# Clean-up between stages, target records read in place, hats' product on GpSimd, and four looked-up tiles in the move pass

### What does this kernel compute?

```python
h = relu(layernorm(x)); x = x + segment_sum(h[dst], src)             # plain
h = relu(layernorm(x)); x = x + spline(h, edge_index, edge_attr)     # spline net:
#   h1 = elu(spline_conv(ones, basis(pseudo), stn1))    125 knots, trilinear weights
#   h2 = elu(spline_conv(h1, basis(pseudo), stn2))      64 wide
#   t  = elu(h2 @ stn3) @ stn4                          3 values a node
#   new_pseudo = clip(pseudo + t[col] - t[row], 0, 1)
#   out = spline_conv(x, basis(new_pseudo), conv)       32 wide
h = relu(layernorm(x)); x = x + segment_sum(h[src] * e[:, None], dst)
h = relu(layernorm(x)); x = x + elu(gru(gat(h, src, dst), h))        # 4 heads, softmax by dst
```

### What does the change do?

The preparation by target is removed: the two passes by target and the attention pass read the sorted records as they lie, with a small array of keep flags beside them, VectorE copies the gather indices out of them, and ScalarE of pass p2 writes the row of low numbers that the attention pass broadcasts. The small weights are loaded during the first sort. The sort's ScalarE hands over the next block numbers before it waits for old scatters. Two preparation stages get a second buffer between VectorE and ScalarE. The sums by block read four blocks an iteration, and SyncE and ScalarE read more of the 98 blocks, GpSimd fewer. Spreading by tile runs at the start of the pass that uses it. The hats' product of the knot pass moves from VectorE to GpSimd. The hidden state's transform runs beside the last sum by block. The move pass looks up four tiles a chunk instead of three, and its broadcast row holds bytes.

```diff
-HIGH = 3
+HIGH = 4
...
+                if by_partition:
+                    dve.drain()
+                    dve.tensor_scalar(tmp_i[:, :], raw[0][:, :], 7, None, ALU.logical_shift_right)
+                    dve.tensor_scalar(spread[:, 0:L], raw[0][:, :], float(NB), None, ALU.mult)
+                    dve.drain()
+                    dve.scalar_tensor_tensor(recs[:, :, 1], tmp_i[:, :], float(1 - NB * P), spread[:, 0:L], ALU.mult, ALU.add)
...
+                def take_blk(i, q):
+                    act.activation(step_blk[:, q], part(blk, i * 2 + q, SC), ACT.Copy).then_inc(step_taken[q], 1)
+
+                def body(i, last=False):
+                    gone = snap(act, i * (16 * SC))
                     for q in range(2):
-                        wait(act, step_placed[q], i)
-                        act.activation(step_blk[:, q], part(blk, i * 2 + q, SC), ACT.Copy).then_inc(step_taken[q], 1)
+                        if isinstance(i, int) and i == 0 and q == 0:
+                            take_blk(0, 0)
+                            take_blk(0, 1)
+                        elif not (last and q == 1):
+                            wait(act, step_placed[1 - q], snap(act, i + q))
+                            act.nop(nofuse=True)
+                            take_blk(i + q, 1 - q)
                         wait(act, scattered[q], gone)
                         act.activation(step_rec[:, q], part(recs, i * 2 + q, SC), ACT.Copy).then_inc(step_filled[q], 1)
                         if beside:
                             beside.scalar(act, i, q)
-                looped(act, SN // 2, body)
+                body(0)
+                with act.Fori(1, SN // 2 - 1) as i:
+                    body(i)
+                body(SN // 2 - 1, last=True)
...
+            @block.sync
+            def _(sp):
+                with nc.allow_non_contiguous_dma(reason="small transposed weights"):
+                    for dst, src in small_weights:
+                        sp.dma_start(dst, src).then_inc(weights_in, 16)
+                wait(sp, weights_in, 16 * len(small_weights))
+                if keep_rows is not None:
+                    sp.dma_start(keep_rows.rearrange("c p t -> p c t"), k["keep"][:, :].rearrange("p (c t) -> p c t", t=CH)).then_inc(kept, 16)
+                if beside:
                     beside.store(sp)
+                if keep_rows is not None:
+                    sp.wait_ge(kept, 16)
...
+R4 = dict(lo=0, col=1, w=2, step=WB, keep=CH * WB, words=CH * (WB + 1))
...
-        knots = ph.sb("knots", [P, PT * 3, 5])
+        knots2 = [ph.sb(f"knots{q}", [P, PT * 3, 5]) for q in range(2)]
...
-                        if q:
-                            dve.wait_ge(packed[0], i + 1)
-                        else:
-                            wait(dve, packed[1], i)
...
-def prepare_by_target(nc, k, rec, r4, lo_rows):
...
+                    if lo_rows is None:
+                        sp.dma_start(recs[:, q, :], at(rec, chunk(c, q, m))).then_inc(loaded[q], 16)
+                    else:
+                        wait(sp, lo_made[q], c(1, m - 1))
+                        sp.dma_start(recs[:, q, 0:CH * WB], at(rec[0], chunk(c, q, m))).then_inc(loaded[q], 16)
+                        sp.dma_start(recs[:, q, r["keep"]:], at(rec[1], chunk(c, q, m))).then_inc(loaded[q], 16)
...
+                def take_cols(c, q, m):
+                    dve.wait_ge(loaded[q], c(LOADED, m))
+                    wait(dve, gathered[q], c(GATHERED, m - 1))
+                    dve.tensor_copy(cols[:, q, :], recs[:, q, 0:CH * WB].rearrange("p (t w) -> p t w", w=WB)[:, :, r["col"]]).then_inc(indexed[q], 1)
...
+                def keep_lo(c, q, m):
+                    free, n = two_before(q, m)
+                    act.wait_ge(loaded[q], c(LOADED, m))
+                    wait(act, lo_stored[free], c(16, n))
+                    act.activation(lo[:, q % 2, :], recs[:, q, 0:CH * WB].rearrange("p (t w) -> p t w", w=WB)[:, :, r["lo"]], ACT.Copy)
+                    act.drain().then_inc(lo_made[q], 1)
+                    act.wait_ge(lo_made[q], c(1, m))
+                    act.dma_start(at(lo_pieces, chunk(c, q, m)), lo[:, q % 2, :]).then_inc(lo_stored[q], 16)
...
+                    v = hats(q)
+                    pool.tensor_tensor(bc[:, :], v[:, :, 1, :].unsqueeze(3).to_broadcast([P, CH, 5, 5]),
+                                       v[:, :, 2, :].unsqueeze(2).to_broadcast([P, CH, 5, 5]), ALU.mult)
                     pool.tensor_tensor(apart[:, q % 2], k["iota"][:, 0:P].unsqueeze(1).to_broadcast([P, HALF, P]),
                                        recs[:, q, o:o + HALF].unsqueeze(2).to_broadcast([P, HALF, P]), ALU.subtract).then_inc(parted[q], 1)
-                    pool.wait_ge(crossed[q], c(1, m))
+                    pool.drain()
...
-                stages(dve, [(0, cross), (2, chain)], DEEP)
+                stages(dve, [(2, chain)], DEEP)
...
+    AT_ONCE = 4
+    READ = 32 if len(results) == 1 else 36
...
+            with eng.Fori(n * READ // AT_ONCE, (n + 1) * READ // AT_ONCE) as i:
+                for j in range(AT_ONCE):
+                    row = eng.value_load(k["last"][0:1, bass.ds(i * AT_ONCE + j, 1)], min_val=0, max_val=LAST_ROW)
+                    for rows, (_, _, tile) in zip(by_row, results):
+                        eng.dma_start(tile[:, bass.ds(i * AT_ONCE + j, 1), :].rearrange("p b w -> p (b w)"), at(rows, row)).then_inc(got[n], 16)
...
+class ByTile:
+
+
+    PIECES, DEEP = T // P, 4
+
+    def __init__(self, ph, k, table, w, spread):
+        self.k, self.blocks = k, table.rearrange("(b p) w -> b (p w)", p=P)
+        self.rows = ph.sb("by_tile", [P, self.DEEP, P * w], BF16)
+        self.spread = spread.rearrange("(n p) w -> n p w", p=P)
+        self.got, self.stored = ph.ring("bt_got", self.DEEP), ph.ring("bt_stored", self.DEEP)
+
+    def gather(self, pool):
+        for n in range(self.PIECES):
+            r = n % self.DEEP
+            wait(pool, self.stored[r], 16 * (n // self.DEEP))
+            pool.indirect_dma_start(out=self.rows[:, r, :], out_offset=None, in_=self.blocks,
+                                    in_offset=bass.IndirectOffsetOnAxis(ap=self.k["tile_block"][:, n:n + 1], axis=0)
+                                    ).then_inc(self.got[r], 16)
+
+    def store(self, sp, pieces):
+        for n in pieces:
+            r = n % self.DEEP
+            sp.wait_ge(self.got[r], 16 * (n // self.DEEP + 1))
+            sp.dma_start(self.spread[n], self.rows[:, r, :]).then_inc(self.stored[r], 16)
+
+    def before_load(self, sp, c, q):
+
+        if isinstance(c.i, int) and c.i == 0:
+            self.store(sp, range(2 * q, min(2 * q + 2, self.PIECES)))
+            sp.wait_ge(self.stored[0], 16)
+        elif q == 0:
+            for r in range(self.DEEP):
+                sp.wait_ge(self.stored[r], 16 * len(range(r, self.PIECES, self.DEEP)))
...
-        turn = ph.sb("turn", [P, 4, P, TURN], BF16)
+        turn = ph.sb("turn", [P, 4, P, TURN], U8)
...
+        own_ps = picks[:, 0, NB * 3:NB * 3 + CH * 3 * W]
...
-                stages(dve, [(0, mask), (1, chain)])
+                stages(dve, [(0, take_cols), (1, mask), (2, chain)])
...
+    r4 = rec_dst.rearrange("(c p t) w -> c p (t w)", p=P, t=CH), keep_rows
...
+        small_weights = [
...
-        prepare_by_target(nc, by_dst, rec_dst, r4, lo_rows)
...
-            by_tile(nc, "bt", k, t_parts, 12, t_spread)
...
+                block_sums(nc, "bs6", by_dst, [(132, sums_att, sums)], gates_beside(k, hs_padded, early["hh_t"], gh))
...
-            transform(nc, "th", k, hs, D, hh_t[:, :], 3 * D, gh)
```

More of the change, by code:

```diff
@@ L16 @@
 BF16 = mybir.dt.bfloat16
+U8 = mybir.dt.uint8
 ALU = mybir.AluOpType
@@ L205, in _, with sort_edges @@
                     sp.wait_ge(stored, 16)
-def sort_edges(nc, name, k, key, fields, rec, W, beside=None):
+def sort_edges(nc, name, k, key, fields, rec, W, beside=None, small_weights=(), keep_rows=None):
     with Phase(nc, name) as ph:
@@ L221, in sort_edges, with count_edges @@
         total = ph.ps("total", [P, 512])
-        count_edges(nc, name + "c", k, key, fields, rec, W, recs, blk, base, hist, rank, total)
-        place_edges(nc, name + "p", k, rec, W, recs, blk, base, hist, ranks, rank, total, beside)
-def count_edges(nc, name, k, key, fields, rec, W, recs, blk, base, hist, rank, total):
+        count_edges(nc, name + "c", k, key, fields, rec, W, recs, blk, base, hist, rank, total, keep_rows is not None)
+        place_edges(nc, name + "p", k, rec, W, recs, blk, base, hist, ranks, rank, total, beside, small_weights, keep_rows)
+def count_edges(nc, name, k, key, fields, rec, W, recs, blk, base, hist, rank, total, by_partition):
     with Phase(nc, name) as ph:
@@ L273, in _ @@
                 dve.tensor_copy(recs[:, :, 0], tmp_i[:, :])
+                if by_partition:
[4 more added lines that the diff above has]
```

(132 more changed lines are left out.)

141 lines of the change are left out of this document (70 added, 71 removed).

### Where does the old version spend its time?

One profiled execution on the slowest core, in us unless ns is written; L12 is line 12 of the kernel. 1 busy time (PEld: TensorE's weight loads), 2 busy tenths in 40 slices (PEclk: granted clock), 3 DMA queues, 4 the chain that ended last, 5 costly groups with the idle time before them and its releaser, 6 DMA issues. The chain is left out here.

```text
span 20020.7 us, 252360 instructions
## 1 busy us (share of the span) xinstructions
PE 11112.2 (56%) x70286; PEld 9134.4 (46%) x70286; DVE 11894.4 (59%) x34275; ACT 4013.6 (20%) x6961; POOL 13576.9 (68%) x13658
## 2 busy tenths in 40 slices
PE   2222054799955555555537745555233348888464
PEld 2111044444435555555523435555233348887464
DVE  6555676555545555555535557777444448887675
ACT  0000075455520000000017740000000000000684
POOL 4777375477757777777727757777677757777673
PEclk7565598899977777777758877777555569999776
DMA  1000243456578888888839989999111111111774
GB/s 27 3 3 3 63 148 124 169 231 232 229 199 257 258 257 258 257 258 258 258 80 285 284 245 318 318 318 306 37 28 28 28 27 33 33 33 30 192 194 96
DMA packets 2286148, 3204.98 MB, mean 160 GB/s; under 512 B 1386086, under 2 KB 1758374, under 8 KB 2260582
## 3 DMA queue, kind: packets, MB, share of 16 engines
q0 software_dynamic: 625184, 1570.57, 27.4%
q1 hardware_dynamic: 1322374, 1308.53, 20.9%
q10 hardware_dynamic: 338496, 324.83, 5.0%
HBM read 1854.66 MB, written 1348.07 MB: 160 GB/s over the span
## 5 line engine op out<-in xcount | busy, mean ns | idle before, releaser
L1092 PE MATMUL c_sums<-c_rows,c_onehot 128*128 128x128 f32 x23296 | 3523.2, 326 | 3002.5 <-DVEq L1067 3002.5
L1092 PEld LDWEIGHTS c_sums<-c_rows,c_onehot 128*128 128x128 f32 x23296 | 3463.4, 242 | 3062.9 <-DVEq L1067 2317.3
L1288 DVE TENSOR_TENSOR c_rows<-c_rows,c_weights 128x256 f32<-128x256 f32 x3328 | 1121.1, 415 | 1654.5 <-DMA c_rows<-z_even,c_recs 1654.5
L555 POOL DMA_INDIRECT rec_dst<-sbp_step_rec,sbp_row x1568 | 1501.2, 957 | 861.8 <-issue 483.2
L1036 POOL DMA_INDIRECT c_rows<-z_conv,c_recs x1664 | 1582.1, 951 | 627.5 <-issue 489.1
L1713 POOL DMA_INDIRECT mx_rows<-q_table,mx_recs x1664 | 1578.6, 949 | 621.7 <-issue 479.3
L1036 POOL DMA_INDIRECT c_rows<-z_odd,c_recs x1664 | 1573.4, 946 | 610.5 <-issue 506.6
L555 POOL DMA_INDIRECT rec_src<-sap_step_rec,sap_row x1568 | 1501.2, 957 | 715.7 <-issue 495.6
L1036 POOL DMA_INDIRECT p_rows<-h_table,p_recs x1664 | 1577.0, 948 | 563.8 <-issue 506.8
L1036 POOL DMA_INDIRECT c_rows<-z_even,c_recs x1664 | 1582.2, 951 | 506.8 <-issue 506.8
L1763 PEld LDWEIGHTS mx_s<-ident,mx_rows 128*128 128x128 f32 x13312 | 1749.9, 191 | 60.2
(11 more groups left out here) (445 smaller groups left out, 20461.1 us busy)
## 6 DMA issues: line engine op xcount, KB each, us to landing
z_conv<-mv_z SPq DMA_DIRECT2D x260, 960.0 KB
z_even<-sbp_product SPq DMA_DIRECT2D x294, 800.0 KB
z_odd<-sbp_product SPq DMA_DIRECT2D x196, 1200.0 KB
sums_pairs<-c_carried ACTq DMA_DIRECT2D x416, 512.0 KB, 4.7
sums_att<-at_carried SPq DMA_DIRECT2D x208, 528.0 KB, 2.9
sums_knots<-kn_carried SPq DMA_DIRECT2D x208, 504.0 KB, 2.8
mv_turn<-turns SPq DMA_DIRECT2D x208, 448.0 KB
at_lo_all<-lo_rows SPq DMA_DIRECT2D x208, 256.0 KB, 3.8
```

The source lines that it names most:

```text
L555: pool.indirect_dma_start(out=rec, out_offset=bass.IndirectOffsetOnAxis(ap=row[:, q, j:j + 1], axis=0), in_=step_rec[:, q, j, :], in_offse ...
L1092: ins = pe.matmul(sums[out](q % 2, j), onehot[:, q % 2, j, :], rhs, start=a == 0, stop=a == len(operands) - 1)
L1288: dve.tensor_tensor(v, v, w[:, j, g].unsqueeze(3).to_broadcast([P, 2, 2, 64]), ALU.mult)
```

### How long did it take before?

| | value |
|---|---|
| median of three runs | 20037.24 us |
| profiled execution, its own time / its span | 20022.44 us / 20020.7 us |
| mean granted TensorE clock | 0.756 of full speed |
| PE busy | 11112.2 us (56%) |
| DVE busy | 11894.4 us (59%) |
| ACT busy | 4013.6 us (20%) |
| POOL busy | 13576.9 us (68%) |
| DMA moved | 3204.98 MB, mean 160 GB/s |

### What happened to the run time?

The kernel now needs 1.4% less time.

The changed kernel takes 19749.41 us, median of four runs (19743.78 to 19752.0), against 20038.7 us for the kernel before in the same comparison. The ratio is 0.9856, with a 95% interval of 0.9842 to 0.987. The change saves 289 us where 527 us were forecast, and the time lies above the range. The saving is 1.4%: it is clear of the noise, but if only 2% or more counts as faster, the two kernels are the same, to which the forecast gave a chance of 0.01.

What follows compares the result with a forecast made beforehand. The prediction took chained stages of GpSimd's back-to-back indirect transfers as the bound. Seam gains of about 475 us plus 45 us in the move pass gave 520 us, hence 19,515; predicted 19,510 us, range 19,350 to 19,670.

Steps and rivals of the forecast that it cites:

- the forecast's sum: Whole kernel: about 475 us gained at the seams between stages plus 45 us in the move pass, 520 us together.
- the passes which gather back to back: Gather passes other than the move pass: same pace, 1.24 us per transfer, and same number of gathers, so no change.
- The fear that reading in place starves them: Two gather passes by target: starved by reading records in place; with a slower move pass, 20,150 us; slower had chance 0.02.
- The step that failed: the move pass: Move pass: four gathers a chunk instead of five, lookup loop from 5.2 to about 6.0 us, 45 us gained over 208 chunks.
- The spreads by tile: Two spreads, each 13 gathers and a store before the next stage: overlapping the next pass gains about 90 us.
- The hats' product on GpSimd: Knot pass: moving the product of two hats from VectorE to GpSimd gains about 20 us.
- The second sort: Sort before the target preparation, PE busy 91%, GpSimd 75 of 80 slots: earlier block numbers gain about 40 us.
- Preparation by target: Seam between the second sort and the next gathers: the pass over the target records goes, about 110 us gained.
- Sums by block: Seven block sums, 42 blocks each on GpSimd: eight fewer save 10 us a sum, some 80 us over all.
- Early weights: Seams between stages: loading the small weights early gains about 50 us.
- The last transform beside a block sum: Last transform, of the hidden state: running it beside a block sum gains about 45 us.
- Preparations: Preparation by source and its later twin: no longer waiting for ScalarE gains about 40 us.

### Why was the prediction too hopeful?

The measured gain is 289 us in the medians and 274 us in the profiled executions. It comes from the seams between stages and from one sort: the stage that prepared the records by target is gone (89 us), the second sort runs 88 us shorter, the sums by block 90 us, the end of the kernel after its last block sum 69 us, the preparation by source 24 us, and smaller seams give the rest. The move pass gives 106 us of it back and the knot pass 27 us. Against the 520 us of the forecast's sum 246 us are missing, and the largest part of them is the move pass: 45 us gained were forecast and 106 us were lost, since TensorE's fourth lookup made its loop with VectorE longer than the gathers that it replaced.

**Which stages set the end.** The forecast held that the passes which gather back to back would not move. That held: the gathers of the pair, corner, p2 and maximum passes changed by 2.5 us or less each, though p2 and the maximum pass now read records in place and VectorE copies out their indices first (0.20 us a chunk). The fear that reading in place starves them did not come true.

**The step that failed: the move pass, 45 us gained by the forecast, 106 us lost.** It took the loop of TensorE's lookups and VectorE's reduction to be 5.2 us a chunk before and 6.0 after, under the 6.24 us of five gathers. The mechanism was the right one and the size was not: after the change the pass needs 6.75 us a chunk. With three looked-up tiles put back and all else kept, the stretch was 1299.2 us; with four tiles but 8 of the 16 lookup matmuls left out, 1181.4 us, against 1404.5. So the fourth lookup is the cause of this loss. Both terms were too small. The forecast shows no row for its 5.2 us; the trace of the kernel before gives about 5.7 (turns of 6.21 us in the mean, less 0.51 us of waits for gathered rows; an estimate). And the fourth tile added about 1.1 us and not 0.8: the lookups grew from 2.84 to 3.62 us and the reduction from 1.07 to 1.38. A turn of 5.52 us without a disturbance does occur, and that is under the 6.24. But in two chunks of eight VectorE must copy out a second piece of the tables between lookups and reduction, and such turns take 8.88 us in the mean; and the lookups take about 4.2 us where the granted clock is mostly at the lower level, at the upper 2.9. The granted clock over the gathers' stretch did rise, from 0.83 to 0.86, and that did not make up for it.

The Trainium skill (Perfetto Trace Analysis, Matmuls) wants independent groups of matmuls to rotate through PSUM banks, so that the copying out of one overlaps the next. The trace fits that: here the lookups stand in one buffer, VectorE waits 398 us for them, and TensorE waits 333 us for VectorE. No run here rotates them, so what it would save is not shown.

**The spreads by tile, 90 us by the forecast, about 9 measured.** The forecast let the two spreads overlap the passes that use them. Before the move pass the phase's removal saves 37 us of seam, but the pass's first row gather comes 41.6 us after its start instead of 5.4. That leaves 1 us up to the first row gather. With that spread put back as a phase the time was 19756.41 us against 19749.41, and the last row gather ended 5 to 9 us later after the block sums. Before the attention pass about 8 us are won. The step took work that is issued inside a stage for hidden work; GpSimd issued it ahead of the gathers that it was to overlap, and they came after it.

**The hats' product on GpSimd, 20 us gained by the forecast, 27 us lost.** VectorE did become free (busy 79% of a window before, 70% after), but GpSimd had only 0.9 us a chunk of room (busy 2.94 of 3.82 us), and the product (0.54 us) took it together with 0.52 us of idle time that the trace puts down to issue; two drains stand there, and their share of it was not measured apart. With the product put back on VectorE the stretch was 792.9 us instead of 823.0. The Trainium skill (GPSIMD Engine Reference, Elementwise — side-by-side cycle accounting) has a two-input elementwise operation, an add of 2048 elements, about twice as slow on GpSimd as on VectorE. Here a product of 200 elements takes 0.54 against 0.38 us, 1.4 times.

**The second sort, 40 us by the forecast, 88 measured.** The reason was right: with the old order of ScalarE's waits put back the kernel took 19839.5 us and the sort 2102.1 us. The forecast read too tight a bound from TensorE's 91% of busy time and GpSimd's 75 of 80 slots: TensorE rose to 96% and GpSimd to 78, and a wait of 553 us on VectorE vanished. At 2015.6 us the sort is within 18 us of the first one, which issues as many scatters.

**The other seams.** Preparation by target: 110 forecast, 89 measured. Sums by block: 80 and 90 (10 for each of five, 40 for the pair of sums before the move pass, where GpSimd gave up 16 reads a sum and not 8; eight on each of seven sums would have made 70). Early weights: 50 and about 25, estimated from what the seams lost beyond their block sums. The last transform beside a block sum: 45, and the end got 69 shorter after that sum. Preparations: 40 and 25, all of it in the one by source, as the seam after the move pass stayed at 120 us. None of these was put back alone: the figures are lengths of stretches in the two traces.

### What carries over to other kernels?

When work moves from the engine that sets the pace to a loop of two others, measure that loop over all the turns of its period, with the odd ones in it and the waits for the old pacemaker taken off, and compare its mean with the new floor. A single clean turn understates it: 5.52 us here against 6.75. Work put at the head of an engine's queue inside a stage is only hidden if what the stage needs first stands before it. A wait can vanish for several times what the stage gains, since the next engine's busy share limits what is left.

### What did the runs show of the hardware?

When half of the lookup matmuls were left out, the granted TensorE clock over the move pass's gathers was 0.65, against 0.86 in the changed kernel, though TensorE was busy 77% of that stretch instead of 72%. The tables' matmuls, which the edit left as they were, took 952 ns each in the mean instead of 633. This is one run; four traces with all lookup matmuls lie at 0.85 to 0.86. Leaving out work on TensorE can make the rest of its work slower. Gathers of 128 rows issued back to back kept to 80 or 81 in 100 us in every pass where nothing held them, whether the rows held 16 bytes or over 2 KB, and whatever the DMA share was, from 0.14 to 0.98.
